# One kernel of two graph layers: whole rows stored in the gather pass, the second attention pass regrouped, scores inside the normalisation, spread padding, predicated ranks

**Profiler page.** How to read it: one execution, slowest core, us unless ns; L and a number is a source line. 1 busy time by engine, 2 the same in 40 slices (tenths; PEclk the granted TensorE clock), 3 DMA queues, 4 the chain that set the end, 5 groups by cost and what they waited for, 6 DMA issues and landing times.

```text
span 11942.8 us, 154685 instructions
## 1 busy us (share of the span) xinstructions
PE 7037.2 (59%) x32485; PEld 5234.4 (44%) x32486; DVE 5680.4 (48%) x12576; ACT 2166.2 (18%) x6442; POOL 8477.5 (71%) x9148
## 2 busy tenths in 40 slices
PE   0830555686876656556655665665656899864331
PEld 0310333453435555555555555555555455432221
DVE  8453444333154444444444444444445555534556
ACT  0310333211251001000100010000001455432111
POOL 5777777777777776777677767776775677645884
PEclk9965787677897688777777776678677899976555
DMA  1310333300102334333433343343333344586002
GB/s 40 121 57 1 98 103 103 68 8 1 27 1 74 102 103 111 103 102 103 111 102 103 102 110 102 103 110 103 102 102 84 33 38 38 31 24 59 13 14 74
DMA packets 619338, 861.86 MB, mean 72 GB/s; under 512 B 321772, under 2 KB 450904, under 8 KB 612696
## 3 DMA queue, kind: packets, MB, share of 16 engines
q0 software_dynamic: 333248, 671.98, 26.6%
q1 hardware_dynamic: 285976, 188.63, 5.9%
HBM read 727.66 MB, written 132.38 MB: 72 GB/s over the span
## 4 chain that ended last, share of the span: by engine, by line
POOL 38%; issue 26%; PE 16%; DMA 7%; DVE 7%; DVEq 3%; ACT 1%; SPq 1%; POOLq 0%; ACTq 0%
POOL ring L625 24%; POOL bins L563 7%; POOL ring L876 7%; PE pb L1143 4%; PE pb L1353 3%; PE pb L1177 2%; DMA ye<-xn 2%; PE pb L1273 2%; PE pb L1264 1%; DVEq L1549 1%; DVE ring L1943 1%; PE pb L1364 1%; DMA ring<-rows,idx 1%; DMA ring<-featA,idx 1%; SPq L771 1%
## 5 line engine op out<-in xcount | busy, mean ns | idle before, releaser
L1353 PE MATMUL pb<-sel,ring 128*128 128x128 f32 x16640 | 3079.8, 361 | 2141.6 <-issue 1665.0
L1353 PEld LDWEIGHTS pb<-sel,ring 128*128 128x128 f32 x16640 | 2857.9, 267 | 2371.4 <-issue 1852.7
L625 POOL DMA_INDIRECT ring<-featA,idx x2496 | 2434.0, 975 | 858.7 <-issue 750.3
L1816 DVE TENSOR_TENSOR big<-big,pb 128x256 f32 x4160 | 1752.1, 421 | 2707.3 <-PE pb L1353 1849.7
L625 POOL DMA_INDIRECT ring<-featB,idx x1664 | 1620.3, 974 | 585.5 <-issue 496.9
L876 POOL DMA_INDIRECT ring<-rows,idx x1120 | 1058.1, 945 | 673.8 <-ACT idx L1041 337.4
L563 POOL DMA_INDIRECT bins<-pay x1024 | 1004.1, 981 | 372.4 <-issue 372.4
L993 ACT COPY idx<-tab 128x4 int32 (+1 forms) x1040 | 201.9, 195 | 4956.0 <-PE pb L1353 4955.9
L563 POOL DMA_INDIRECT bins<-big x782 | 832.2, 1064 | 367.3 <-issue 290.4
L1884 DVE TENSOR_REDUCE ring<-pb 128x4 f32<-128x512 f32 x1120 | 704.8, 683 | 711.4 <-PE pb L1405 678.6
L641 DVE TENSOR_TENSOR sel<-iota_r,tab 128x512 f32<-128x512 f32 x1252 | 871.1, 696 | 312.2 <-issue 304.7
(11 more groups left out here) (384 smaller groups left out, 7459.2 us busy)
## 6 DMA issues: line engine op xcount, KB each, us to landing
hr<-big SPq DMA_DIRECT2D x49, 1024.0 KB, 3.9
ring<-featA,idx POOLq DMA_INDIRECT x2496
ring<-featB,idx POOLq DMA_INDIRECT x1664
ye<-xn SPq DMA_DIRECT2D x196, 128.0 KB
big<-ye SPq DMA_DIRECT2D x196, 128.0 KB, 3.0
ring<-rows,idx POOLq DMA_INDIRECT x1120
bins<-pay POOLq DMA_INDIRECT x1024
ring<-hr,idx POOLq DMA_INDIRECT x832, 2.8
```

The lines of the kernel that those rows point to most:

```text
L625: nc.gpsimd.indirect_dma_start(dst_of(s), None, table, bass.IndirectOffsetOnAxis(ap=idx[:, s, :], axis=0)).then_inc(S(f"{ph}_got{g}"), 16)
L1353: m = te_.matmul(sums(s)[:, h * P:h * P + P], ring[:, s, h * P:h * P + P], sel[:, s, :], start=True, stop=True)
L1816: v.tensor_tensor(o, o, sums(s), ALU.add)
```

**Old kernel.**

- time, median of 3: 11908.6 us
- profiled execution, its own time and its span: 11944.75 us, 11942.8 us
- granted TensorE clock, mean: 0.757 of full speed
- TensorE matmul / weight load, busy: 7037.2 / 5234.4 us
- VectorE busy: 5680.4 us
- ScalarE busy: 2166.2 us
- GpSimd busy: 8477.5 us
- DMA packets, under 512 B of them: 619338, 321772
- GpSimd L891, building `sel` for the second attention pass: x1120, 693.6 us busy
- VectorE L1943, adding into `a_sum`: x560, 166.5 us busy from 9700 us on
- VectorE L512, L514, L516, L510, ranks (700 to 1215 us): 2350, 1225, 1226, 890 ns each, x49
- GpSimd L876, gathers of the first attention pass: x1120, 945 ns each

**Reference program.**

```python
# 6250 nodes x 256 features (f32); 100000 edges (src, dst); 131072 attention edges (gat_edges)
xn = layernorm(x)
x = x + relu(segment_sum((xn @ W_rel)[src, etype] * norm, dst) + xn @ W_loop + h_bias) + linear_attention0(xn)
x = x + routed_ffn(layernorm(x))
xn = layernorm(x)
out = xn
for _ in range(5):                                   # graph convolution
    agg = segment_sum(out[src], dst) / max(deg, 1)
    out = relu((0.1 * xn + 0.9 * agg) @ W_gcn)
x = x + out + linear_attention1(xn)
xn = layernorm(x)                                    # graph attention gives the gates of 4 experts
h = (xn @ W_gat)                                     # 16 numbers a node: 4 heads x 4 experts
e = leaky_relu(a_src[src] + a_dst[dst])              # edges with dst >= 6250 drop out
ee = exp(e - segment_max(e, dst)[dst])
agg = segment_sum(h[src] * ee, dst) / segment_sum(ee, dst) + b_gat
gates = softmax(top2(layernorm(agg).mean_over_heads))
x = x + sum_e gates_e * (gelu(xn @ W1_e + b1_e) @ W2_e + b2_e)
```

**Modification.**

- The gather pass stores all 26 numbers of a row (`ag` is widened from 20 to 26), and the second pass reads them back into `a_gr`.
- Second attention pass: VectorE builds the 16 `sel` matrices of a step in one bf16 instruction, where GpSimd built them in 16; GpSimd does the eight additions into `a_sum`, where VectorE did them; TensorE and ScalarE turn the matrices of step n+2 instead of n+1, and the looked-up node values have two buffers.
- The product with `w_gat` is done tile by tile inside the last layer norm, from `xt`, instead of in a pass of its own that first copied `xt` to `xn`; `bn_stats` of a tile follows its last addition in the last convolution layer. The formulas of the norm itself stand in a function of their own, unchanged.
- Padding entries get spread source rows (`iota` with a step between partitions) instead of row 0.
- The ranks of the second graph come from a uint8 comparison, a scan and a predicated copy, where a comparison, a scan, a product and a sum stood, and comparison and copy are woven in between the scans.

```diff
     rows26 = dram("rows26", (NP, C26))
-    ag = dram("ag", (NP // NT * (T2 // RING), RING * C20))
+    ag = dram("ag", (NP // NT * (T2 // RING), RING * C26))
     ye = [dram(f"ye{e}", (NP, D)) for e in range(NX)]
...
         STEPS = max(T1, T2 // 2)
+        members2 = [k_arr[2][1].bitcast(mybir.dt.uint8)[:, i * J2:(i + 1) * J2] for i in range(3)]
+        scans2 = [k_arr[2][2], k_arr[2][4]]
         it_row = cut(ringf, 2 * J2, [STEPS])
...
         a_eg = cut(tabf, NT * 12 + RING * 30 + 64, [RING, 8])
-        a_part = cut(tabf, NT * 12 + RING * 38 + 64, [RING // 2, C20])
+        a_parts = [cut(tabf, at, [RING // 2, C20]) for at in (NT * 12 + RING * 38 + 64,
+                                                              NT * 12 + RING * 38 + 64 + RING // 2 * C20 + RING * C20)]
         a_rest = cut(tabf, NT * 12 + RING * 38 + 64 + RING // 2 * C20, [RING, C20])
         a_res8 = cut(tabf, NT * 12 + RING * 38 + 64 + RING // 2 * C20 + RING * C20, [NT, 8])
-        a_lo = [cut(ringf, 3786 + RING * b, [RING]) for b in range(2)]
+        lo_half = cut(ringf, 1160, [T2], BF16)
+        iota_half = cut(ringf, 1160 + T2 // 2, [P], BF16)
         a_gr = cut(ringf, 0, [2, RING, C26])
-        a_st = cut(ringf, 0, [2, RING, C20])
         a_rows = cut(ringf, 832, [NT, C26])
...
             bin_offsets(dve, 2)
-            with dve.Fori(0, NT, 1) as h:
-                v.tensor_scalar(mask, hi, iota_r[:, col(h)], None, ALU.is_equal)
-                dve.drain()
-                v.tensor_tensor_scan(scan, on, mask, off[:, col(h)], ALU.mult, ALU.add)
-                dve.drain()
-                v.tensor_tensor(scan, scan, mask, ALU.mult)
-                dve.drain()
-                v.tensor_tensor(rank, rank, scan, ALU.add)
+            with dve.Fori(0, NT // SEVEN, 1) as c:
+                v.tensor_scalar(members2[0], hi, iota_r[:, col(c * SEVEN)], None, ALU.is_equal)
+                dve.drain()
+                for i in range(SEVEN):
+                    if i:
+                        v.copy_predicated(rank, members2[(i - 1) % 3], scans2[(i - 1) % 2])
+                    v.tensor_tensor_scan(scans2[i % 2], on, members2[i % 3], off[:, col(c * SEVEN + i)],
+                                         ALU.mult, ALU.add)
+                    if i + 1 < SEVEN:
+                        v.tensor_scalar(members2[(i + 1) % 3], hi, iota_r[:, col(c * SEVEN + i + 1)], None,
+                                        ALU.is_equal)
+                    dve.drain()
+                v.copy_predicated(rank, members2[(SEVEN - 1) % 3], scans2[(SEVEN - 1) % 2])
                 dve.drain()
...
                     sp.wait_ge(S(f"ga_got{b}{half}"), rnd * (8 * 16) + 8 * 16)
-                sp.dma_start(ag[bass.ds(it * P, P), :].rearrange("p (s c) -> p s c", c=C20),
-                             a_gr[:, b, :, 0:C20]).then_inc(S(f"ga_st{b}"), 16)
+                sp.dma_start(ag[bass.ds(it * P, P), :].rearrange("p (s c) -> p s c", c=C26),
+                             a_gr[:, b, :, :]).then_inc(S(f"ga_st{b}"), 16)
                 if prev:
...
             def rows_back(n, b):
-                sp.dma_start(a_st[:, b, :, :], ag[bass.ds(n * P, P), :].rearrange(
-                    "p (s c) -> p s c", c=C20)).then_inc(S(f"gb_rows{b}"), 16)
+                sp.dma_start(a_gr[:, b, :, :], ag[bass.ds(n * P, P), :].rearrange(
+                    "p (s c) -> p s c", c=C26)).then_inc(S(f"gb_rows{b}"), 16)
             rows_back(0, 0)
...
-            for f, W in ((fill1, W1R), (fill2, W2R)):
+            for f, W, n, row in ((fill1, W1R, FILL, R), (fill2, W2R, FILL2, 1)):
                 fv = f.rearrange("p (t w) -> p t w", w=W)
+                step = row * ((N - n) // P)
+                assert (P - 1) * step + (n - 1) * row < N * row
                 g.memset(f, 0)
                 pool.drain()
+                g.iota(fv[:, :, 0], [[row, n]], base=0, channel_multiplier=step)
                 g.memset(fv[:, :, 1].bitcast(F32), -1.0)
...
-            pool.wait_ge(S("ga_dmm"), NIT2 * RING + RING)
-            pool.wait_ge(S("ga_nsel"), NIT2 * NG)
             with pool.Fori(0, NIT2 // 2, 1) as q:
                 for b in range(2):
                     n = q * 2 + b
-                    pool.wait_ge(S("gb_mm"), n + 1)
-                    pool.nop(nofuse=True)
-                    g.tensor_copy(a_lo[b], tab2[:, bass.ds(n * RING, RING), 1].bitcast(F32))
-                    pool.drain()
-                    for s in range(RING):
-                        ins = g.tensor_scalar(a_sel[b][:, s, :], iota_r[:, :], a_lo[b][:, s:s + 1], None, ALU.is_equal)
-                        if s % GRP == GRP - 1:
-                            ins.then_inc(S("gb_sel"), 1)
+                    hits = nc.values_load_multi_w_load_instructions(
+                        hit2[0:1, bass.ds(n * (RING // 2), RING // 2)], engines=(mybir.EngineType.Pool,),
+                        min_val=0, max_val=NT - 1)[1]
+                    pool.wait_ge(S("gb_part"), n + 1)
+                    for pair in range(RING // 2):
+                        o = node(a_sum, hits[pair])
+                        g.tensor_tensor(o, o, a_parts[b][:, pair, :], ALU.add)
+                        dr = pool.drain()
+                    dr.then_inc(S("gb_sum"), 1)
...
             selT(0)
-            with act.Fori(0, NIT2 - 1, 1) as n:
+            selT(1)
+            with act.Fori(0, NIT2 - 2, 1) as n:
                 weights(n)
-                selT(n + 1)
+                selT(n + 2)
+            weights(NIT2 - 2)
             weights(NIT2 - 1)
...
-            ln_tensor(pe, 3)
             pe.wait_ge(S("w_gat"), 16 * 6)
-            pe.wait_ge(S("ln_xt"), 4 * NT)
-
-            def gt(t, te, slot, first, last):
-                pe.wait_ge(S("st"), t + (6 * NT + 1))
-                if not first:
+
+            def gt(t):
+                pe.wait_ge(S("ln_xt"), 3 * NT + t + 1)
+                if t > 1:
                     pe.wait_ge(S("gt_dve"), t - 1)
-                mm2(pb[slot][:, 0:16], slot, lambda h: a_wg[:, h, :], 16).then_inc(S("gt_mm"), 1)
-            tiles(pe, gt)
+                for h in range(2):
+                    m = te_.matmul(pb[2 + t % 2][:, 0:16], xt[:, t, h, :], a_wg[:, h, :], start=(h == 0), stop=(h == 1))
+                m.then_inc(S("gt_mm"), 1)
+            for t in range(NT):
+                pe.wait_ge(S("ln_normed"), 3 * NT + t + 1)
+                if t > 1:
+                    pe.wait_ge(S("ln_xt"), 3 * NT + t - 1)
+                for h in range(2):
+                    m = te_.transpose(pb[t % 2][:, h * P:h * P + P], xn[:, t % 2, h * P:h * P + P], ident[:, :])
+                m.then_inc(S("ln_turned"), 1)
+                if t:
+                    gt(t - 1)
+            gt(NT - 1)
...
-            def turn(n, b, groups=range(NG)):
-                for g in groups:
-                    pe.wait_ge(S("gb_sel"), n * NG + (g + 1))
+            def turn(n, b):
+                pe.wait_ge(S("gb_sel"), n + 1)
+                for g in range(NG):
                     if g >= 2:
...
-            def node_values(n, hits):
+            def node_values(n, b, hits):
                 for s in range(RING):
                     if s % GRP == 0:
                         pe.wait_ge(S("gb_selT"), n * NG + (s // GRP + 1))
-                    m = te_.matmul(pb[2][:, s * 24:s * 24 + 24], a_selT[:, s, :], node(a_am3, hits[s // 2]),
+                    m = te_.matmul(pb[2 + 3 * b][:, s * 24:s * 24 + 24], a_selT[:, s, :], node(a_am3, hits[s // 2]),
                                    start=True, stop=True)
...
-            def step(n, b):
-                hits = pe_hits(n + 1)
-                turn(n + 1, 1 - b, range(NG // 2))
-                weighted(n, b)
-                turn(n + 1, 1 - b, range(NG // 2, NG))
-                node_values(n + 1, hits)
             pe.wait_ge(S("ga_red"), NIT2 * RING + 4)
             pe.sem_inc(S("gb_mm"), 2)
             pe.wait_ge(S("self_z"), 1)
-            turn(0, 0)
-            node_values(0, pe_hits(0))
+            for b in range(2):
+                turn(b, b)
+                node_values(b, b, pe_hits(b))
             with pe.Fori(0, NIT2 // 2 - 1, 1) as q:
-                step(q * 2, 0)
-                step(q * 2 + 1, 1)
-            step(NIT2 - 2, 0)
+                for b in range(2):
+                    n = q * 2 + b
+                    hits = pe_hits(n + 2)
+                    weighted(n, b)
+                    turn(n + 2, b)
+                    pe.wait_ge(S("gb_z"), n + 1)
+                    node_values(n + 2, b, hits)
+            weighted(NIT2 - 2, 0)
             weighted(NIT2 - 1, 1)
-
...
                         v.tensor_tensor(xs[:, t, :], xs[:, t, :], fin_slots[t % 4], ALU.add).then_inc(S("gc_x4"), 1)
+                if layer == LAYERS - 1 and whole(k):
+                    dve.drain()
+                    for t in whole(k):
+                        v.bn_stats(st[:, t, :], xs[:, t, :])
...
-            ln_vector(dve, 3)
-
-
```

(122 more changed lines are left out.)

**Outcome.** Faster: a run takes 4.3% less time than it did.

The kernel takes 11396.5 us (median of four runs, 11394.17 to 11398.67) where the kernel before takes 11908.9 us beside it: 512 us less, a ratio of 0.957 with a 95% interval of 0.9554 to 0.9587. The forecast was 11315 us with a range of 11190 to 11450.

What follows compares the result with a forecast made beforehand. GpSimd's issue of indirect DMAs was taken to bound the gather stages, and the DMA engines where only padding is left. The terms 250 + 90 + 205 + 30 + 20 = 595 us less gave 11315 us, range 11190 to 11450.

Steps and rivals of the forecast that it cites:

- Late steps of the first attention pass: First attention pass, late padding tiles: slow from many reads of row 0; spread rows give 20 us a step, 250 us less.
- Ends of the gather passes: End of each 832-tile pass: GpSimd's standstill on padding goes, 15 to 20 us for each of five or six passes, 90 us.
- Whole rows stored: Gather pass: long packets relieve DMA engines that don't bound the early steps, so nothing was counted.
- Second attention pass: Second attention pass: GpSimd's part leaves the loop, a step falls from 12.2 to 9.3 us, 205 us less over 70 steps.
- Norm and product with `w_gat`: Before the attention: separate product pass of 42 us and statistics of 16 us go, products sit between transposes, 30 us net.
- Ranks: Rank loop of the second graph: the shorter loop, hidden behind GpSimd's scatter, disturbs it less, 20 us.
- The way to the other side that was named: Attention passes: late steps slow for another reason, second-pass step 15 us; kernel about 11950 us; chance of slower 0.02.

**Why the prediction was right, and which of its terms missed.**

The kernel became 512 us faster (11908.9 to 11396.5 us), and the forecast was 594 us with a range of 459 to 719. The main cause is the spread of the padding's source rows: put alone into the kernel before, it takes 11945.5 us to 11572.1 us, on a chip where the kernel before is 36 us slower. The rest comes mainly from the regrouped second attention pass. The two overlap, as all of the change without the spread takes 11945.5 us to 11670.7 us there. The terms below are measured as stages in the traces; the profiled execution of the kernel before was 36 us longer than its timed median, and which term holds them is not known.

**Late steps of the first attention pass: 250 us forecast, 231 measured.** The forecast took the pass from 9284 to 10945 us, where the trace has its first gather at 9297 and its last maximum at 10936 us. It read a DMA share of 0.87 at 22 GB/s, in steps that gather only padding, as many reads of one address. That reading was right: with the rows spread, and nothing else changed, GpSimd issues 121 gathers in 150 us to the end instead of 78, and every step takes 20.0 us. With the padding back at row 0 in the changed kernel the share is 0.92 again, 85.9% by the gathers' own packets against 11.1% with distinct rows, and the kernel takes 11670.7 us.

**Ends of the gather passes: 90 us forecast, about 119 measured in the five convolution layers.** The forecast counted 15 to 20 us for each of five or six passes. With the spread alone these layers are 111 us shorter. GpSimd's pause between two layers fell from about 41 to 16 us, and each of the four layers that end in such a pause became 25 to 30 us shorter, the fifth 9 us, and the relational gathers 3 us. The mechanism was right and the term sized too small.

**Whole rows stored: nothing forecast.** That holds for the change as a whole, since with spread rows the pass has the same length with short packets (1397.0 us between first and last gather) and with long ones (1397.1). The reason given, that the engines don't bound the early steps, leaves out the late ones: with row 0 still read, the changed kernel has 1525.0 us where the kernel before has 1604.1, and the long packets are the only change in this pass.

**Second attention pass: 205 us forecast, 158 measured.** This is the step of the prediction that was off most. It put a step at 9.3 us, by VectorE's messages, a selection of 1.3 to 2.5 us and some waiting; the step takes 10.07 us, where the kernel before had 12.36 (the forecast: 12.2). Of the 158 us, 17 came already with the spread alone, and why is open. The selection takes 2.29 us, near the upper end. The Trainium skill, "VectorE: DVE Perf Modes", section "Side-by-side: where the cycles go for N=2048 bf16", puts 2048 bf16 elements without a packed mode at about 2293 ns; the trace agrees with 2285 to 2293 ns, so the bf16 tables brought no speed-up over one element a cycle. The Trainium skill, on the same page, section "What auto-detection actually checks", wants every tensor in 16 bits with steps of one for the packed mode, and the broadcast of `lo_half` has a step of zero; no run here changes that step. The larger miss was a loop that the forecast didn't see. TensorE loads eight tile numbers into registers, 2.9 us on its sequencer, after the look-up and before the weighted sum; VectorE can't select again until that sum is done. From 10870 to 10990 us every weighted sum started within 0.15 us of the end of these loads, and 0.74 or 1.24 us after the messages it sums were ready. Moving the exponential ahead of two of ScalarE's copies, which the forecast had named as the wait, gained nothing (11406.4 us); moving the loads behind the weighted sum gave 11343.2 us at 9.19 us a step; and both together 11255.8 us at 7.97 us a step.

**Norm and product with `w_gat`: 30 us forecast, 29.6 measured.** The 196 products take 43.0 us as before (42.0), but transposes and products together take 58 us instead of 79, and of the 16 us of separate statistics about 10 are saved.

**Ranks: 20 us forecast, nothing measured.** The forecast took a shorter VectorE loop to disturb GpSimd's scatters less. The last scatter is issued at 1215.1 us, later than before (1208.5 us). A scatter's issue lasts until about 0.8 us after the VectorE instruction under which it started, so about one gets through per instruction. A round of the shorter loop lets little more than two through, under its scan and its copy, one in 2.0 us (103 in 211 us); the old one lets through one in 1.7 us (184 in 309 us). With the old loop in the changed kernel the scatters end at 1206.0 us and the kernel takes 11397.5 us, no different, on another chip; on that same chip a kernel with the new loop and a second pass of the same length took 11406.4 us.

The way to the other side that was named, a step of the second pass of 15 us through serial additions on GpSimd, did not come: GpSimd waits 4.6 us in the mean step.

**What to carry to other kernels.**

Give padding entries of a gather source rows that differ; entries without meaning still cost bandwidth, and 128 reads of one row a gather cost the late part of a pass a third of its issue rate (78 gathers in 150 us instead of 121). When a stage is a loop over several engines, list the non-busy work too, register loads above all, and place it where its engine waits anyway; shortening a loop that stands behind the one that holds the step shows nothing until that one is shortened (nothing alone, 87 us afterwards). A view that names the last semaphore as the releaser can miss the sequencer's own work, so look at what the engine's sequencer did until the start. Judge VectorE's work beside GpSimd's indirect DMAs by how often one of its instructions ends, not by its length alone.

**What the runs showed of the hardware that was not expected.**

- Indirect reads of one HBM row are slow: late in the first attention pass the engines moved 22 GB/s in all at a DMA share of 0.87, and with distinct rows and nothing else changed 39 GB/s at a share of 0.40, at the same 26 numbers (104 B) a row. The gathers' packets alone took 85.9% of the engines' time for 2714 packets with row 0 and 11.1% for 3845 with distinct rows, where both kernels store whole rows. Stores to another buffer wait too: in 10350 to 10900 us of the kernel before, ScalarE waited 184.9 us for the stores of the experts' outputs.
- The issue of an indirect DMA on GpSimd waits out VectorE's instruction: in the rank loops it ended 0.77 to 0.83 us after a scan of 2.34 us, a predicated copy of 1.29 us and a product or sum of 1.23 us alike, and took 0.96 us with VectorE idle. Under additions with one input in PSUM it kept 0.94 to 0.95 us.
- The GpSimd additions (L906) have a median of 0.22 us, but 66 of the 560 take 2.2 us in the mean, as the one that starts at 11008.33 us, just behind VectorE's selection at 11008.27 us. The Trainium skill, "SBUF — State Buffer", section "Who interferes with whom", says that a VectorE instruction with two SBUF inputs contends with a GpSimd instruction that reads SBUF; the trace agrees, and here it costs nothing, since GpSimd has time left.
- From 2340 to 2400 us TensorE is busy throughout, with a granted clock of 0.50 (1.2 GHz) in the kernel before and 1.00 (2.4 GHz) in the changed kernel, on the same work (first fence before, second after; the clock stands ahead of the DMA share):

```profile
2340.00:2400.00 60.00, 60.00 (x172) 40.06 (x171) 5.52 (x19) 15.92 (x57) 42.93 (x46) 0.50 0.02 1
```

```profile
2340.00:2400.00 60.00, 60.00 (x316) 42.51 (x315) 10.20 (x35) 29.32 (x105) 42.93 (x46) 1.00 0.02 1
```

  The kernels with the spread alone, with row 0 back, with the old rank loop or with one of the last two moves alone had 0.50 there, and the one with both moves 1.00, so the level follows none of the changed parts. Dense stages that had finished 80 us earlier (3594 instead of 3674 us) brought 11 us, as GpSimd's second scatter ends only at 3664 us. What sets the level there stays open, as does why the kernel before differs by 36 us between two chips.
